# Moving ScalarE's copies around the Exp table load, and one output matmul to the next step, in a windowed-attention and feed-forward chain on one core

### Which function is being tuned?

```python
x = layernorm(x + attention(x, Wq, Wk, Wv))
x0 = x
for i in range(6):
    # attention: 16 heads of 64, windows of 32 tokens that also see the window before
    q, k, v = split(shift(x) @ Wqkv[i]); q = l2norm(q) * q_scale[i]; k = l2norm(k) * k_scale[i]
    q, k = rotary(q), rotary(k)
    a = softmax(mask(8.0 * q @ k.T)) @ v
    x = a @ Wo[i] + x
    # feed-forward, inner size 341
    y = shift(x); xn = (y - mean(y)) / sqrt(var(y) + 1e-5) * ln_g[i] + ln_b[i]
    a, gate = split(xn @ W1[i] + b1[i])
    x = a * gelu(gate) @ W2[i] + b2[i] + x
x = layernorm(x0 + x)
```

### What does the change do?

Only the order and the waits of ScalarE's and TensorE's lists change; VectorE, GpSimd and the DMAs keep theirs.

- In steps with u = 7, ScalarE copies the turned k and q (`keys`, `queries`) before the Exp of the step, which carries the table load after the last Gelu; in the other steps they stay behind it.
- In steps with u = 0, both engines take the turned probabilities (`turn_probabilities`, `probabilities`) after the projection of the unit (on ScalarE between the plain copy and the square).
- The square and scaling for the feed-forward's variance move from the end of step v = 4 into step v = 5.
- ScalarE's copy of V waits for the DMAs that read its buffer three steps ago, and no longer for the step's matmuls of probabilities and values.
- The fifth output matmul, `out(f, 4)`, moves from the end of step v = 2 to a place behind the projection of step v = 3.

```diff
 # ScalarE, step(n)
-                if 0 <= m3 < N:
-                    ... (pT copy: now probabilities(m3))
+                if u:
+                    probabilities(m3)
+                ff(n, 0)
                 if n < N:
                     act.wait_ge(proj_done, n + 1)
...
                     nc.scalar.activation(raw..., QK..., ACT.Copy).then_inc(raw_done, 1)
+                if u == 0:
+                    probabilities(m3)
+                if n < N:
                     need(act, red_done, n)
                     nc.scalar.activation(sq..., QK..., ACT.Square).then_inc(sq_done, 1)
+                ff(n, 1)
                 if n < N:
                     act.wait_ge(v_done, n + 1)
-                    need(act, pv_done, n - 2)
+                    if n >= 3:
+                        act.wait_ge(vwin_in[(n - 3) % 2], landed(n - 3))
                     nc.scalar.activation(vn[:, n % 3]..., VB, ACT.Copy).then_inc(v_copied, 1)
-                ff(n, 0)
+                ff(n, 2)
+                if u == UNITS - 1:
+                    keys(m)
+                    queries(m)
                 if 0 <= m2 < N:
                     act.wait_ge(sub_done, m2 + 1)
...
                     nc.scalar.activation(pr[:], sm[:], ACT.Exp).then_inc(exp_done, 1)
...
+                if u < UNITS - 1:
+                    keys(m)
+                if 0 <= m3 < N:
+                    ... (oT copy, unchanged)
+                if u < UNITS - 1:
+                    queries(m)
+                ff(n, 3)
 # ScalarE, ff(n, spot)
-                    if (v, spot) == (4, 1):
+                    if (v, spot) == (5, 0):
                         act.wait_ge(dev_done, f + 1)
                         need(act, var_done, f)
                         nc.scalar.activation(fsq[:], F1, ACT.Square).then_inc(fsq_done, 1)
+                    if (v, spot) == (5, 1):
                         need(act, xn_done, f)
                         nc.scalar.activation(fd[:], F1, ACT.Identity, scale=...).then_inc(fdg_done, 1)
-                    if (v, spot) == (6, 2):
+                    if (v, spot) == (6, 3):
                         gelu(f, 0, FB)
                         gelu(f, 1, F1)
-                    if (v, spot) == (7, 0):
+                    if (v, spot) == (7, 2):
                         gelu(f, 2, FB)
 # TensorE, step(n)
-                if 0 <= m3 < N:
-                    ... (turns of pr: now turn_probabilities(m3))
+                if u:
+                    turn_probabilities(m3)
                 if n < N:
                     ... (projections of q, k and v)
+                if u == 0:
+                    turn_probabilities(m3)
                 ff(n, 3)
...
+            def turn_probabilities(m3):
+                if 0 <= m3 < N:
+                    pe.wait_ge(exp_done, m3 + 1)
+                    pe.wait_ge(kt_copied, 2 * min(m3 + 2, N))
+                    for h in range(HP):
+                        last = turn(KB[:, h * P:(h + 1) * P], pr[:, 2 * h:2 * h + 2, :]...)
+                    last.then_inc(pt_done, 1)
 # TensorE, ff(n, spot): inside (v, spot) == (2, 2) before
+                    if (v, spot) == (3, 3):
                         pe.wait_ge(ot_copied, (f + 1) * UNITS)
                         out(f, 4)
```

More of the change, by code:

```diff
@@ L518, in step @@
                 m, m2, m3 = n - 1, n - 2, n - 3
-                if 0 <= m3 < N:
-                    act.wait_ge(pt_done, m3 + 1)
-                    need(act, pv_done, m3)
-                    nc.scalar.activation(pT[:].rearrange("p h t -> p (h t)"), KB, ACT.Copy).then_inc(pt_copied, 1)
+                if u:
+                    probabilities(m3)
+                ff(n, 0)
                 if n < N:
@@ L552, in step, with probabilities, keys @@
                                          ACT.Copy).then_inc(mask_done, 1)
+                if u < UNITS - 1:
+                    keys(m)
+                if 0 <= m3 < N:
+                    it3, hf3, j3 = m3 // UNITS, m3 % UNITS // NT, m3 % NT
+                    act.wait_ge(ot_done, m3 + 1)
+                    need(act, y_half, 2 * it3 - 1 + hf3)
+                    nc.scalar.activation(oT[:, hf3 * HP:(hf3 + 1) * HP, j3 * P:(j3 + 1) * P],
+                                         OB.rearrange("p (h t) -> p h t", t=P), ACT.Copy).then_inc(ot_copied, 1)
+                if u < UNITS - 1:
+                    queries(m)
+                ff(n, 3)
+            def probabilities(m3):
+                if 0 <= m3 < N:
+                    act.wait_ge(pt_done, m3 + 1)
+                    need(act, pv_done, m3)
+                    nc.scalar.activation(pT[:].rearrange("p h t -> p (h t)"), KB, ACT.Copy).then_inc(pt_copied, 1)
+            def keys(m):
                 if 0 <= m < N:
@@ L561, in step, with queries @@
                                              KB[rows, :].rearrange("p (h t) -> p h t", t=P), ACT.Copy).then_inc(kt_copied, 1)
-                ff(n, 1)
-                if 0 <= m3 < N:
[L565 to L569, removed]
+            def queries(m):
                 if 0 <= m < N:
@@ L573, in step @@
                     nc.scalar.activation(qT[:].rearrange("p h t -> p (h t)"), VB, ACT.Copy).then_inc(qt_copied, 1)
-                ff(n, 2)
             def gelu(f, c, bank):
@@ L1122, in step @@
                 ff(n, 2)
+            def turn_probabilities(m3):
+                if 0 <= m3 < N:
+                    pe.wait_ge(exp_done, m3 + 1)
+                    pe.wait_ge(kt_copied, 2 * min(m3 + 2, N))
+                    for h in range(HP):
+                        last = turn(KB[:, h * P:(h + 1) * P], pr[:, 2 * h:2 * h + 2, :].rearrange("p h d -> p (h d)"))
+                    last.then_inc(pt_done, 1)
             def gate(f, c, bank):
```

### What does the profiler show before the change?

One profiled execution on the slowest core, in us unless ns is written; L12 is line 12 of the kernel. 1 busy time (PEld: TensorE's weight loads), 2 busy tenths in 40 slices (PEclk: granted clock), 3 DMA queues, 4 the chain that ended last, 5 costly groups with the idle time before them and its releaser, 6 DMA issues.

```text
span 4179.4 us, 104655 instructions
## 1 busy us (share of the span) xinstructions
PE 3803.0 (91%) x39020; PEld 2307.4 (55%) x39020; DVE 3519.3 (84%) x4720; ACT 2965.8 (71%) x4841; POOL 2272.7 (54%) x1242
## 2 busy tenths in 40 slices
PE   6878769999999999999999999999999999999995
PEld 3434335555556555565555555555655555555553
DVE  5666659889889888889888898888898888889885
ACT  3444447777777777777777777777777777777773
POOL 1000046666666666666666666666666666666662
PEclk9999989999999999999999999999999999999997
DMA  2000002222222222222222322222222222222221
GB/s 64 3 5 3 3 23 60 58 57 57 64 71 63 56 59 57 73 67 56 58 57 56 80 60 57 58 56 68 72 58 57 56 58 76 64 56 57 57 56 35
DMA packets 282819, 224.92 MB, mean 54 GB/s; under 512 B 68342, under 2 KB 275828, under 8 KB 282356
## 3 DMA queue, kind: packets, MB, share of 16 engines
q1 hardware_dynamic: 282356, 218.70, 20.7%
HBM read 21.33 MB, written 2.10 MB: 6 GB/s over the span
## 4 chain that ended last, share of the span: by engine, by line
issue 35%; PE 26%; POOL 21%; DVE 11%; ACT 7%; POOLq 0%; ACTq 0%; DVEq 0%
POOL rn L415 11%; POOL heads_qk L404 9%; PE banks L1066 8%; PE banks L1087 5%; PE banks L883 4%; PE banks L1072 4%; ACT kT L560 3%; PE banks L1126 3%; DVE mx L748 2%; PE banks L1099 2%; DVE sm L752 2%; ACT banks L550 2%; DVE heads_qk L787 1%; DVE heads_qk L780 1%; DVE qkr L797 1%
## 5 line engine op out<-in xcount | busy, mean ns | idle before, releaser
L404 POOL TENSOR_TENSOR heads_qk<-heads_qk,tab 128x1024 f32<-128x1024 f32 x384 | 951.0, 2476 | 619.3 <-ACT heads_qk L529 619.0
L415 POOL TENSOR_TENSOR rn<-cl,neghalf 128x16 f32<-128x16 f32 x384 | 1126.6, 2934 | 32.0
L1066 PE MATMUL banks<-wqkv,stream 128*128 128x512 f32 x1536 | 729.1, 597 | 1.8 <-ACT stream L474 1.3
L529 ACT ACTIVATE heads_qk<-banks 128x1024 f32<-128x1024 f32 x384 | 394.5, 1027 | 316.4 <-PE banks L1066 312.2
L797 DVE TENSOR_TENSOR qkr<-heads_qk,rn 128x1024 f32<-128x1024 f32 x384 | 483.0, 1258 | 58.3 <-POOL rn L415 53.9
L787 DVE TENSOR_TENSOR heads_qk<-heads_qk 128x1024 f32<-128x1024 f32 x384 | 470.4, 1225 | 15.4 <-POOL heads_qk L404 2.3
L538 ACT ACTIVATE vn<-banks 128x512 f32<-128x512 f32 x384 | 229.5, 598 | 349.8 <-PE banks L1099 349.8
L883 PEld LDWEIGHTS banks<-ident,qkr 128*128 128x128 f32 x3072 | 354.7, 141 | 219.6 <-issue 185.5
L766 DVE TENSOR_REDUCE ss<-heads_qk 128x16 f32<-128x1024 f32 x384 | 464.4, 1209 | 8.0 <-ACT heads_qk L532 8.0
L780 DVE TENSOR_TENSOR heads_qk<-heads_qk,tab 128x1024 f32<-128x1024 f32 x384 | 466.3, 1214 | 0.8 <-issue 0.8
L748 DVE TENSOR_REDUCE mx<-banks 128x8 f32<-128x512 f32 x384 | 265.2, 691 | 234.3 <-PE banks L1087 231.3
(11 more groups left out here) (135 smaller groups left out, 7012.0 us busy)
## 6 DMA issues: line engine op xcount, KB each, us to landing
p_vwin<-vn SPq DMA_DIRECT2D x1536, 64.0 KB, 2.1
qv<-vn SPq DMA_DIRECT2D x768, 64.0 KB, 2.1
qv<-vn SPq DMA_DIRECT2D x1344, 32.0 KB, 1.9
wqkv<-in_L_ffn_Wqkv_dram SPq DMA_DIRECT2D x12, 768.0 KB, 5.2
wo<-in_L_ffn_Wo_dram SPq DMA_DIRECT2D x6, 512.0 KB, 4.3
xin<-in_L_attn_x_dram SPq DMA_DIRECT2D x8, 256.0 KB, 2.9
w<-in_L_ffn_W_dram SPq DMA_DIRECT2D x6, 341.0 KB, 3.8
out_dram<-y SPq DMA_DIRECT2D x4, 256.0 KB, 2.3
```

Source lines behind the costliest of these rows:

```text
L404: pool.tensor_tensor(qs_.rearrange("p (a h) d -> p a h d", a=2), raw.rearrange("p (a h) d -> p a h d", a=2), tab[:, l % 2, 2 * j + 1, :].r ...
L415: pool.tensor_tensor(rn[:], cl[:], neghalf[:], ALU.pow).then_inc(rn_done, 1)
L1066: last = nc.tensor.matmul(QK[:, i, :], stream[:, batch(b, at, P)], wqkv[:, i * INNER + hf * 512:i * INNER + hf * 512 + 512], start=True, s ...
```

### How fast was the old version?

| what | value |
|---|---|
| median of 3 runs (lowest to highest) | 4180.22 us (4179.77 to 4182.61) |
| the profiled execution: its own time, its span | 4181.26 us, 4179.4 us |
| busy over the span: TensorE, VectorE, ScalarE, GpSimd | 3803.0, 3519.3, 2965.8, 2272.7 us (91, 84, 71, 54%) |
| one iteration of eight steps, 2005.56 to 2078.78 us | 73.22 us |
| busy in it: TensorE, VectorE, ScalarE, GpSimd | 69.21, 65.22, 56.05, 46.12 us |
| granted TensorE clock in it, share of full speed | 1.00 |

### Did it help?

Slower: a run takes 3.3% more time than it did.

| kernel | median us (lowest to highest) | ratio to before, 95% interval |
|---|---|---|
| before, on the same chip | 4181.41 (4179.77 to 4182.7) | |
| changed | 4324.76 (4320.81 to 4327.98) | 1.0332 (1.0315 to 1.0349) |

The change costs 143 us, about 3.0 us in each of 48 iterations: the forecast direction, nearly six times the forecast size. The profiled execution of the changed kernel spans 4320.4 us, at a mean granted TensorE clock of 0.971 (before: 0.985).

The account below looks back on a forecast made before the run. The prediction took TensorE to set an iteration's pace, so only its gaps could be won; 1.1 us lost less 0.6 won, some 0.5 us in each of 48 iterations, gave +24 us: 4204 us, range 4145 to 4236.

Parts of the forecast that it names:

- the forecast direction: Whole kernel: predicted slower; chance of slower by over 0.2% 0.58, within 0.2% 0.15, faster by over 0.2% 0.27.
- the forecast size: Whole kernel: some 0.5 us lost in each of 48 iterations, or +24 us.
- TensorE sets the pace, and the 1.77 us gap at the border from u = 7 to u = 0 goes: Only TensorE's gaps can be won; the projection of u = 0 needs neither Exp nor kT, starting about 1.8 us earlier.
- Exp, and VectorE's sum behind it, come 1.8 us later: In u = 7 Exp waits behind the copies: 1.19 us for kT, some 0.5 for qT, a short wait for turned k.
- So the normalised q and k end 1.8 us later, at 2047.2, and the turn of the results loses 1.1 us: Normalised q and k end near 2047.2 instead of 2045.4; the results' turn waits until 2049.3 instead of 2048.2, each iteration.
- the forecast's sum: Per iteration: 1.1 us lost at the turn of the results less 0.6 us won at the oT wait, some 0.5 us.
- The fifth output matmul wins 0.59 us: Moving this matmul removes its wait for oT: 4.1 us in 7 times, 0.59 us each.
- The earlier copy of V wins nothing: On ScalarE: no gain, since Exp is then released by VectorE's subtraction at about the same moment.

### Why the prediction had the direction and not the size

The main cause: in u = 7 the changed kernel copies the turned k and q ahead of the Exp that carries the table load. Exp comes about 2.1 us later, and so does VectorE's chain behind it (sum of the probabilities, rotation, normalised q and k), which TensorE needs in the next step. With only these copies put back the kernel took 4188.65 us (ratio 1.0006 to before); with only this part of the change made (and the later turn of the probabilities that goes with it), 4358.86 us (1.0418). The whole change took 4324.76 us (1.0332).

Beside it stands a second cost, which the late Exp does not bring about: in the new order of u = 0 a product of GpSimd and one of VectorE run at once, and VectorE's takes 3.04 instead of 1.22 us. Whole iterations at full clock show the size of both. Before the change an iteration took 73.22 us, with the change 75.68. With the copies of k and q put back it took 73.26 us, with the overlap removed 73.87, with both 71.61. So in each iteration the late Exp costs 2.3 to 2.4 us, the overlap 1.7 to 1.8, and what the change wins without either is 1.6: 2.42 + 1.65 - 1.61 = 2.46 us.

- *TensorE sets the pace, and the 1.77 us gap at the border from u = 7 to u = 0 goes.* Right: the projection of u = 0 follows at once, and TensorE's waits for the copies of k fell from 27.4 to 11.8 us in a stretch of 612 us. The wait that came back was a longer one, and for another copy: about 2.5 us for the turned probabilities, whose copy now stands behind a copy that waits for VectorE's rotation.
- *Exp, and VectorE's sum behind it, come 1.8 us later.* Right, a little low. Counted from the start of TensorE's last pair of feed-forward matmuls in u = 7 (2038.57 us before, 2017.63 us after), the sum started at 1.07 us before and at 3.13 us after, 2.06 us later. The copies wait 0.62 us for the turned k.
- *So the normalised q and k end 1.8 us later, at 2047.2, and the turn of the results loses 1.1 us.* This is the step that failed. It carried the old duration of the multiplication, 1.22 us, into a new order. In the new order GpSimd's sine product of u = 0 starts right behind the sum that ends VectorE's rotation of u = 7, 0.41 us ahead of VectorE's multiplication, and that one takes 3.04 us. Its end came 3.88 us later, not 1.8, and the first turn of u = 1 came 3.14 us later, not 1.1. The row that could have warned was in the trace of the kernel before: GpSimd's product there took 2.78 instead of 2.37 us, because VectorE had begun first. With the overlap removed and the clock at full, the rest of the forecast nearly holds: the first turn of u = 1 came 1.32 us later, and an iteration took 0.65 us more than before, where the forecast's sum was 0.5.
- *The Trainium skill has this as a rule.* Its page "SBUF — State Buffer", section "Summary: rules for kernel authors", says that where VectorE has two SBUF inputs while the GpSimd instruction reads SBUF, the second one to issue blocks until the first has finished. The trace agrees for these two products: GpSimd's ended at 2027.27 us, VectorE's at 2028.35, 1.08 us later. It does not agree for every such pair: a VectorE product with two SBUF inputs kept its 1.21 us (from 2032.80 us) inside a GpSimd power that reads SBUF and took 2.93 us (from 2031.82).
- *How much is the overlap?* Holding GpSimd's product of u = 0 back until VectorE's multiplication is done, and nothing else, took the changed kernel from 4324.76 to 4262.89 us. These some 60 us are less than 48 x 1.8 = 86, the worth at full clock, since the clock fell in 42 of 46 iterations, and a fall now cost about 1.0 us where VectorE's chain had hidden it. TensorE's wait for the copy of the turned probabilities held nothing of it back at full clock: with that wait taken away as well an iteration took 73.89 us, against 73.87. Taking it away alone made the kernel slower (4386.02 us), with a wait of 3.81 us for the normalised k in its place.
- *The clock was in no term of the sum.* Behind the gaps of 2.5 us the granted clock fell from 1.00 to 0.50 in 35 of 46 iterations. In 14 of them the fall came some 5 us later, and an iteration took about 77.4 instead of 75.7 us. Where it came right behind the gap it cost nothing: TensorE waited for VectorE's chain in any case.
- *The fifth output matmul wins 0.59 us.* The wait went. The whole change is 0.86% faster than its losing part alone (1.0418 less 1.0332), some 36 us; 48 x 0.59 = 28 us of it fit this wait. *The earlier copy of V wins nothing* was probably too strict: a wait of 0.2 us for it in each iteration went too, 48 x 0.19 = 9 us. The two were not tried apart, nor was the move of the squares.

The sum as measured, for an iteration in which the clock cost nothing: 3.14 - 0.59 = 2.55 us, against 2.46 by the iterations' lengths (75.68 less 73.22); 48 x 2.46 = 118 us, and about 24 us with the clock's late fall, make 142 of the 143 us. Of the 119 us that the forecast was short, the overlap holds 48 x 1.8 = 86 and the clock about 24.

What the change could have won was there too. With the copies of k and q behind Exp and GpSimd's product held back in u = 0, everything else of the change kept, the kernel took 4107.34 us, 0.9817 of before (0.9801 to 0.9834).

### What carries over to other kernels?

When a reorder lets an engine start earlier or later, look at what it will then run beside, and do not carry an instruction's duration from the old order into the new: here two products of VectorE and GpSimd changed places, and the one on the critical path went from 1.22 to 3.04 us. Before a copy is moved ahead of a table load, ask who else waits for the instruction behind that load; here the wait went from TensorE to VectorE, which is busy for 65 of 73 us and feeds TensorE one step later. The largest wait in the list need not be the cause: taking it away moved it to the next producer, and with the longer gap (3.8 in place of 2.5 us) the clock fell in all of 46 iterations instead of 35. And a gain is to be looked for at one level of the clock: the overlap's removal showed its 1.8 us only in iterations that kept the full clock.

### What did the runs show of the hardware?

- Of two products of VectorE and GpSimd on 128x1024 elements in SBUF, the later one ran longer. VectorE's took 3.04 us when GpSimd began 0.41 us ahead, and 1.22 when it began first; then GpSimd's took 2.78 instead of 2.37. GpSimd's power on 128x16 elements, 2.93 us long, did no such thing: a product of VectorE's rotation inside it (at 2032.80 us of the changed kernel) kept its 1.21 us.
- TensorE's granted clock fell to its 1.2 GHz level behind gaps of about 2.5 us, but only in 35 of 46 iterations, and not always at the same place: one iteration had the same gaps and kept 1.00 throughout (75.68 us), one fell just behind the gap and lost nothing more (75.69 us), one fell five microseconds later and took 77.33 us. With the overlap removed, a fall right behind the gap cost 1.0 us (74.91 us against 73.87).
